# Factors of heads' tiles 2 to 5 in the weights' spread, GpSimd work of the third stage later, output norm of the fifth stage sooner, fewer constant products

## What was changed

Of the 6 tiles of heads, tiles 2 to 5 get their factor by 8 more columns of the spread's own products; VectorE copies these 8 columns to where the factor is used. Tiles 0 and 1 keep their own products, issued ahead of the spread of tile 2. In window 2 the low parts of the last two pieces of the attention weights, and in windows 0 to 2 the additions of beta, are issued some tiles later; in window 4 the output norm of the last chunk is issued some tiles sooner, and the split of the ninth weight group one tile sooner. Twelve calls of constant products are left out.

```diff
-    o_w, o_e, d_sum, d_st = sig("w_pi", QJ), sig("w2_pi", QJ), sig("dots_sum", QJ), sig("dots_steps", 2)
+    o_w, o_e, d_sum, d_st = sig("w_pi", QJ), sig("w2_pi", QJ), sig("dots_sum", QJ), sig("dots_steps", 6)
...
     YPLAN = plan(ystats=(5, 5, 6, 6), ymoments=6, centred=(8, 8, 9, 9), yadded=(10, 11, 11, 12))
+    YLAST = plan(ystats=(5, 5, 6, 6), ymoments=6, centred=(7, 7, 8, 8), yadded=(9, 9, 10, 10))
+    BETA = [(12, 13, 13, 14)] * (NC - 1) + [(9, 10, 11, 12)]
...
-    SPLIT = {(0, 11): 0, (3, 12): 1, (3, 14): 2, (4, 2): 3, (4, 4): 4, (4, 6): 5, (4, 8): 6, (4, 10): 7, (4, 13): 8}
+    SPLIT = {(0, 11): 0, (3, 12): 1, (3, 14): 2, (4, 2): 3, (4, 4): 4, (4, 6): 5, (4, 8): 6, (4, 10): 7, (4, 12): 8}
...
-    AT_HIGH, AT_LOW = {3: 0, 4: 1, 9: 2, 11: 3}, {4: 0, 5: 1, 10: 2, 12: 3}
+    AT_HIGH, AT_LOW = {3: 0, 4: 1, 12: 2, 14: 3}, {4: 0, 5: 1, 14: 2, 15: 3}
...
-                    if w < NC and 9 <= t < 9 + NP:
-                        beta_added(w, t - 9)
+                    for p in range(NP):
+                        if w < NC and t == BETA[w][p]:
+                            beta_added(w, p)
...
             def times_pi(c, j):
                 dve.wait_ge(pb_done.sem, pb_done.at(c, j + 1))
+                if j == 2:
+                    dve.wait_ge(f_done.sem, f_done.at(c, 1))
+                if j >= 2:
+                    dve.tensor_copy(factor[:, j], banks[:, MA + j % 2, NT:PQ]).then_inc(d_st.sem, 1)
                 dve.tensor_tensor(sq[:, j], ws[:, j], banks[:, MA + j % 2, 0:NT], ALU.mult).then_inc(o_w.sem, 1)
...
             def inverse(c):
                 dve.wait_ge(d_sum.sem, d_sum.at(c, QJ))
-                dve.wait_ge(f_done.sem, f_done.at(c, 1))
+                dve.wait_ge(d_st.sem, d_st.at(c, 4))
...
-                        out_norm(t, w - 1, YPLAN)
+                        out_norm(t, w - 1, YLAST if w == NC else YPLAN)
...
+                if j == 2:
+                    spread_factor(c)
+                n = NT if j < 2 else PQ
-                pe.matmul(banks[:, MA + j % 2, 0:NT], heads[:, 128 * j:128 * j + 128], pq_h[:, 0:NT], start=True, stop=False)
-                pe.matmul(banks[:, MA + j % 2, 0:NT], heads[:, 128 * j:128 * j + 128], pq_l[:, 0:NT],
+                pe.matmul(banks[:, MA + j % 2, 0:n], heads[:, 128 * j:128 * j + 128], pq_h[:, 0:n], start=True, stop=False)
+                pe.matmul(banks[:, MA + j % 2, 0:n], heads[:, 128 * j:128 * j + 128], pq_l[:, 0:n],
                           start=False, stop=True).then_inc(pb_done.sem, 1)
 
             def spread_factor(c):
                 pe.wait_ge(pq_split.sem, pq_split.at(c, 4))
-                for j in range(QJ):
+                for j in range(2):
...
-                    if t == A["factor"]:
-                        spread_factor(m)
...
                         if m == 1:
-                            keep_busy(8)
+                            keep_busy(2)
                         x_main_pe(pe, n_att(m + 1), m)
...
                         if m < 2:
-                            keep_busy(5)
+                            keep_busy(4 - 2 * m)
                         logits(m, m % 2)
                     if t == A["gturn"]:
                         if m == 0:
-                            keep_busy(6)
+                            keep_busy(4)
                         gates_pe(pe, M1, m, MC, gx1)
```

More of the change, by code:

```diff
@@ L1593, in inverse @@
                 dve.wait_ge(d_sum.sem, d_sum.at(c, QJ))
-                dve.wait_ge(f_done.sem, f_done.at(c, 1))
+                dve.wait_ge(d_st.sem, d_st.at(c, 4))
                 dve.tensor_tensor(factor, dots, factor, ALU.mult).then_inc(d_st.sem, 1)
-                dve.wait_ge(d_st.sem, d_st.at(c, 1))
+                dve.wait_ge(d_st.sem, d_st.at(c, 5))
                 dve.tensor_scalar(factor, factor, 1.0, -1.0, ALU.add, ALU.mult).then_inc(d_st.sem, 1)
-                dve.wait_ge(d_st.sem, d_st.at(c, 2))
+                dve.wait_ge(d_st.sem, d_st.at(c, 6))
                 dve.reciprocal(factor, factor).then_inc(d_rec.sem, 1)
```

## The program it belongs to

```python
# end of the first mixture of experts
moe_out = jnp.einsum('bseh,bse->bsh', expert_out, sparse)
return _layer_norm(x + moe_out, gamma, beta)
...
def _L1_attn_ref(x, w_qkv, temp, w_out, b_out):       # the second attention
    w = (x @ w_qkv).reshape(b, n, h, -1).transpose(0, 2, 1, 3)
    norm = jnp.sqrt(jnp.sum(w * w, axis=2, keepdims=True))
    w_normed = w / jnp.maximum(norm, 1e-12)
    logits = jnp.sum(w_normed * w_normed, axis=-1) * temp
    Pi = jax.nn.softmax(logits, axis=-1)
    Pi_norm = Pi / (jnp.sum(Pi, axis=-1, keepdims=True) + 1e-08)
    dots = jnp.einsum('bhn,bhnd->bhd', Pi_norm, w * w)[:, :, None, :]
    attn = 1.0 / (1.0 + dots)
    out = -(w * Pi[..., None]) * attn
    return out.transpose(0, 2, 1, 3).reshape(b, n, -1) @ w_out + b_out
```

## The kernel as it stood

| what | value |
|---|---|
| median of 3 runs | 514.41 us (514.04 to 515.44) |
| profiled execution, its own time | 515.08 us |
| its span in the profile, granted clock | 513.3 us, 0.994 |
| TensorE products busy | 459.4 us (90%), 4050 records |
| TensorE weight loads busy | 436.9 us (85%) |
| VectorE busy | 340.4 us (66%), 1055 |
| ScalarE busy | 274.2 us (53%), 626 |
| GpSimd busy | 258.7 us (50%), 318 |
| chain that ended last | TensorE 48%, VectorE 21%, ScalarE 9%, issue 8%, GpSimd 5%, DMA 1% |

### Profiler output for the unedited kernel

The page is one execution under the profiler, slowest core; times in us unless marked ns, Lnnn a source line. Parts: engine busy times, 40 slices in busy tenths (PEclk is TensorE's granted clock), DMA queues, the critical chain, the costliest instruction groups (busy, mean ns, idle before and its releaser), DMA issues.

```text
span 513.3 us, 11125 instructions
## 1 busy us (share of the span) xinstructions
PE 459.4 (90%) x4050; PEld 436.9 (85%) x4050; DVE 340.4 (66%) x1055; ACT 274.2 (53%) x626; POOL 258.7 (50%) x318
## 2 busy tenths in 40 slices
PE   2989988899999998778989799998999999999992
PEld 2978977788998998777878798897999899899992
DVE  4546557646576746797866799788866787665541
ACT  4344546664667366755558756574357534533330
POOL 0655733545345423955557698865535362433341
PEclk9999999999999999999999999999999999999997
DMA  8900010400110024002005253021100030003000
GB/s 299 419 24 0 3 42 3 153 1 1 57 41 1 2 59 147 1 3 74 22 1 172 90 144 103 2 58 60 50 18 1 6 105 19 3 6 102 20 2 18
DMA packets 22071, 29.90 MB, mean 58 GB/s; under 512 B 7404, under 2 KB 17460, under 8 KB 21504
## 3 DMA queue, kind: packets, MB, share of 16 engines
q1 hardware_dynamic: 22016, 29.19, 17.4%
HBM read 28.18 MB, written 0.99 MB: 57 GB/s over the span
## 4 chain that ended last, share of the span: by engine, by line
PE 48%; DVE 21%; ACT 9%; issue 8%; POOL 5%; DMA 1%; DVEq 0%; POOLq 0%; SPq 0%; ACTq 0%
PE banks L222 21%; DVE z_raw L1745 3%; ACT xn L287 3%; PE banks L664 3%; PE banks L640 2%; PE banks L1972 2%; PE banks L1968 2%; PE banks L1973 2%; PE banks L1970 2%; PE banks L1969 2%; DVE score_max_recip L550 2%; PE banks L2086 2%; POOL z L1123 1%; DVE stats L264 1%; DVE ctx_low L1609 1%
## 5 line engine op out<-in xcount | busy, mean ns | idle before, releaser
L1123 POOL TENSOR_TENSOR z<-z_raw,zh 128x296 fp32r<-128x296 f32 x136 | 114.3, 842 | 178.6 <-ACT zh L1317 178.4
L1317 ACT ACTIVATE zh<-z_raw 128x296 fp32r<-128x296 f32 x136 | 60.7, 446 | 76.2 <-DVE z_raw L1745 75.9
L1732 DVE TENSOR_TENSOR z_raw<-gates,banks 128x296 f32<-128x296 f32 (+1 forms) x88 | 40.4, 459 | 33.7 <-PE banks L222 27.5
L1312 ACT ACTIVATE banks<-banks 128x296 f32<-128x296 f32 x72 | 29.1, 404 | 50.1 <-PE banks L222 50.0
L222 PE MATMUL banks<-xh,gate_up_high 128*128 128x296 f32 x144 | 46.4, 323 | 5.9 <-DVE z_raw L1745 3.2
L222 PE MATMUL banks<-xr,gate_up_low 128*128 128x296 f32 x144 | 43.1, 299 | 0.0
L222 PE MATMUL banks<-xl,gate_up_high 128*128 128x296 f32 x144 | 43.1, 299 | 0.0
L222 PE MATMUL banks<-xr,gate_up_high 128*128 128x296 f32 x144 | 43.1, 299 | 0.0
L222 PE MATMUL banks<-xh,gate_up_low 128*128 128x296 f32 x144 | 43.0, 299 | 0.0
L222 PE MATMUL banks<-xh,big 128*128 128x296 f32 x128 | 33.1, 340 | 9.5 <-DVE z_raw L1745 8.8
L1309 ACT ACTIVATE banks<-banks,pack 128x296 f32<-128x296 f32 x64 | 30.5, 477 | 17.5 <-PE banks L222 17.3
(11 more groups left out here) (279 smaller groups left out, 1513.3 us busy)
## 6 DMA issues: line engine op xcount, KB each, us to landing
gates<-gate_rows_of_chunks SPq DMA_DIRECT2D x68, 148.0 KB, 3.7
gate_up_low_raw<-in_w_ffn SPq DMA_DIRECT2D x9, 512.0 KB, 4.6
big_raw<-in_w_ffn SPq DMA_DIRECT2D x3, 1024.0 KB, 14.2
big_raw<-in_patches SPq DMA_DIRECT2D x3, 888.0 KB, 10.8
down_low_raw<-in_w_ffn SPq DMA_DIRECT2D x9, 128.0 KB, 4.4
mid_raw<-in_w_att SPq DMA_DIRECT2D x1, 1152.0 KB, 7.6
mid_raw<-in_patches SPq DMA_DIRECT2D x2, 444.0 KB, 4.4
out<-h SPq DMA_DIRECT2D x4, 222.0 KB
```

The costliest lines, as they stand in the source:

```text
L1123: pool.tensor_tensor(zl[:, s % RING1], zg[:, s % RING1], zh[:, s % RING1].bitcast(F32), ALU.subtract).then_inc(low_done, 1)
L1312: act.activation(gate_bank(s), gate_bank(s), ACT.Silu).then_inc(activated, 1)
L1317: act.activation(zh[:, s % RING1], zg[:, s % RING1], ACT.Copy).then_inc(high_done, 1)
L1732: dve.tensor_tensor(z[q:q + n], gates[e][q:q + n], banks[q:q + n, UP, 0:NT], ALU.mult).then_inc(times_up_done, 2 * n // 128)
```

## Timing with the edit

New time over old: 0.9893, so faster.

The changed kernel took 511.20 us, the median of 14 runs (508.78 to 513.79). The kernel before, run beside it, took 516.65 us (514.04 to 519.56, 14 runs). The ratio is 0.9893, with a 95% interval of 0.9874 to 0.9912. Applied to the 514.41 us of the first three runs it gives 508.9 us; 508.0 us was forecast. The profiled execution of the changed kernel took 512.26 us, with a span of 510.4 us and a mean granted clock of 0.986.

What follows compares the result with a forecast made beforehand. TensorE was taken to bound the kernel, 459.4 of 513.3 us busy. Factors 2.3 us, constants 1.8, third stage 1.5 and ninth group 2.0, less 1.2 for copies, gave 6.4 us: 508.0 us, range 504.5 to 512.3.

Steps and rivals of the forecast that it cites:

- Third stage: Third stage: moving GpSimd's weight remainder and beta additions later gives back about 1.5 us net of TensorE's 3.1 us wait.
- Ninth weight group: Fetched only after the output norm; an earlier norm should remove about 2 us of TensorE's 2.6 us in two waits.
- Constant products: Twelve left out, 24 records, 2.8 us of TensorE, 1.8 on the path; in the fifth stage nearly all of 1.4 us.
- Factor products: 32 of 48 eight-column products go, 3.4 us, 2.3 on the path; sixteen VectorE copies, 2.4 us, cost 1.2 us.
- the two waits forecast at 3.5 us together: Third stage's later GpSimd work, 1.5 us, and the ninth weight group's earlier fetch, 2.0 us.
- the strongest way to a slower kernel: Constants held the clock up, or copies and moved remainder delay the attention chain in four stages: about 516 us; slower 0.05.

## Review

### Why the prediction was right in sum and wrong in two of its terms

The change made the kernel faster by 1.07% (0.9893, 0.9874 to 0.9912), 5.5 us, where 6.4 us was forecast. The main cause is the work that was moved to later tiles in the third stage, GpSimd's subtractions for two weight remainders and its small additions: left where it was, it held up VectorE, and TensorE behind it. With that work alone put back, the changed kernel stood at 0.9964 (0.9939 to 0.9990) of the time before, which loses 3.7 us of the 5.5 us. The second cause is the earlier fetch of the ninth weight group, 2.5 us when it alone was taken back. Each of the two has 1.6 to 1.9 us to either side: both are clear of zero, but that the first is the larger is only the better estimate. The mean granted clock differs between runs of one kernel, and the time goes with it. A straight-line fit of time to clock over 136 runs of all nine kernels compares them at the same clock; by it the two parts are worth 3.0 and 2.6 us, with 0.8 us to either side.

- *Third stage, forecast 1.5 us: right in mechanism, mis-sized.* Two output-norm products of VectorE took 3.60 us while GpSimd subtracted and added without a gap, and TensorE waited 3.1 us behind them. Moved apart, they take 0.73 us. Taken out of the whole, this part is worth 3.7 us; made alone it gave 0.9962 (0.9927 to 0.9996), 2.0 us. The forecast took off half of the wait for harm where the work lands. In the profiled changed kernel some of this harm is seen: its lead (how much sooner it reaches the same tile) over the kernel before falls from 3.8 to 2.9 us at the start of the fourth stage. The moved remainders of 1.82 and 1.01 us stand just before that ahead of GpSimd's attention products; that they cause this was not tried.
- *Ninth weight group, forecast 2.0 us out of 2.6 us of waits: right in mechanism, its waits misread.* The group can be fetched only after the output norm; with an earlier norm the fetch is issued at 331.5 us, where it was issued at 340.6 us before (and at 340.8 us in the changed kernel with this part taken back). But of the 2.6 us, 0.9 us ended at 334.7 us, before that fetch was issued: it was a wait for an earlier group. The ninth group's own wait was 1.7 us (2.3 us with the part taken back), and that one goes. The other stays at 1.0 to 1.1 us in three of the four profiled kernels with the earlier norm; it is gone only in the profiled changed kernel, where TensorE had just stood 3.2 us for another reason. Taken out of the whole the part is worth 2.5 us; made alone it gave 0.9972 (0.9948 to 0.9997), 1.4 us.
- *Constant products, forecast 1.8 of 2.8 us on the path: this step failed.* Left out alone they gave 1.0001 (0.9959 to 1.0042); put back into the whole, 0.9897 against 0.9893. Either interval alone nearly reaches 1.8 us or includes it; the two together do not. The argument was that in the fifth stage ScalarE had ended its norm 1.6 us before the constants did, so that nearly all of their 1.4 us there would be path. That was true as far as the next product: in the profiled changed kernel the lead grows from 3.0 to 4.3 us there. But the shift moved two centring products of VectorE, a part of the output norm, to where GpSimd's eight instructions from 315.50 to 322.58 us cover them. They took 7.37 us, TensorE waited 3.2 us, and its clock was granted at half for 6.8 us. With the constants back the same products took 2.05 us and the clock stayed full. In the three other profiled executions without these constants they took 6.78, 6.77 and 5.99 us, and TensorE waited 3.2, 3.2 and 1.8 us behind them. With the constants in place TensorE waited there at most 0.2 us in all five. The products' own length is not decided by the constants alone: with them in place, the output norm moved alone showed 4.96 us and the factors alone 4.89 us, against 1.47 us in the kernel before and 2.11 us with the GpSimd work moved alone. In the profiled changed kernel the gain was earned and given back within 15 us. That this is also what cancels it in the other runs is an inference from one profile of each kernel: the profiled executions with and without the constants are 3.0 us apart, the medians 0.4 us.
- *Factor products, forecast 2.3 us less 1.2 us of copies: this step failed.* 32 products, 3.5 us of TensorE, went, and 16 copies on VectorE came; alone this gave 1.0015 (0.9991 to 1.0038), so 0.8 us slower with an interval of 0.5 us faster to 2.0 us slower. The freed time came back as waits: with this part alone, TensorE's waits for VectorE's tile product were 13.7 us in all, against 12.1 us. In the fourth stage VectorE's reductions wait for GpSimd's products (0.7 and 0.3 us, with the change as without it), which reads as an attention chain that runs over these two engines, so that TensorE gets no nearer to its end by having less to do; no run tried this by itself. Between 360 and 370 us VectorE is busy 9.72 of 10 us in the changed kernel and 8.53 in the one before. Whether the copies' 16 x 0.17 us = 2.7 us cost more than the products gave, or both lie off the path, isn't separated, and this part was not taken out of the whole.

So that the sum came out is in part luck: 2.9 us forecast for the constants and the factors less copies were worth nothing that can be measured, and the two waits forecast at 3.5 us together gave 3.7 and 2.5 us when each was taken out. These two are no exact sum, since each interval is about 0.25 to 0.3% to either side.

As the strongest way to a slower kernel the prediction had named that the constants were holding the granted clock up. In the profiled execution the clock did fall in the fifth stage, but it fell within the 3.2 us in which TensorE stood behind a held product of VectorE. The kernel before had mean granted clocks between 0.976 and 0.990 in most of its later runs as well, so that a clock below 0.994 is no mark of the change. In three of the profiled executions (the earlier norm alone, the constants left out alone, and the whole with the third stage's work put back) the clock also stood at 0.54 to 0.57 from 95 to 100 us, in the first stage, which the first two of these edits do not touch. So the spans of two profiled executions are not compared as a price here.

The Trainium skill, on the page SBUF — State Buffer, section "Who interferes with whom", says that a VectorE instruction with two inputs in SBUF, the on-chip memory, contends with a GpSimd instruction that reads SBUF. The third stage agrees: with GpSimd's work beside them VectorE's two products took 3.61 us, and with it moved away 0.73 us. The same page says under "SBUF: two separate sides" that whichever starts first has the shared ports for its whole instruction. If that means a wait for one instruction, the measurement differs: a product took 7.04 us, far longer than any one of GpSimd's instructions beside it (at most 1.30 us), and ended only with GpSimd's run. The held product of the third stage took 2.94 us and ended at 226.95 us, after two of GpSimd's instructions had ended (at 225.96 and 226.74 us) and before its run did, at 227.40 us.

### What to carry to other kernels

When a product of VectorE shows several times its usual duration, look at what GpSimd did in the same microseconds: an unbroken run of its instructions can hold it, and moving that run a few tiles can be worth more than removing work from the busiest engine. Here some 6 us less work for TensorE, at 90% busy, gave nothing measurable, and one hold of 3 us undone gave 3.7 us. A gain read from one wait has to be followed past the next meeting of engines: in the profiled changed kernel 1.3 us won at 320 us was lost again, and 3 us more, behind one held product of VectorE. Two waits on the same line can also be for different data: compare the time at which a wait ends with the time at which the data was fetched.

### What the runs showed of the hardware

A VectorE product of 74x192 with two SBUF inputs took 0.41 us by the median, and up to 7.04 us beside a gapless run of eight GpSimd instructions of 0.47 to 1.30 us each (least, median and longest, in ns):

```profile
L1657 DVE SCALAR_TENSOR_TENSOR y<-y,out_mv,pack x16: 404/409/7041, 161.9 to 322.7; 74x192 f32<-74x192 f32 x16
```

It was not bound to happen: in the kernel before, two such products that started at 319.35 us, in the middle of a like run, took 1.47 us together. What decides between the two wasn't tried.

The granted clock of TensorE fell to half at 322.4 us, within a wait of 3.2 us in which it had no products, and stayed there for 6.8 us. In the run with the constants back, TensorE was busy 3.70 us of the 4 us from 320 us on, and the clock stayed at 1.00. In the two other profiled executions in which TensorE waited 3.2 us at this place the clock went to half as well.
